# Each 512-column fp32 product in two halves in neighbouring slots, query and key products in another bank, and six batches in flight

## What was changed

Every fp32 product of the stages in `IN_TWO` (512 columns in one matmul, or four tiles of 128) is issued in two halves, in slots T and T + 1; the one who reads the result comes one slot later. Query and key products write the bank `end` in place of `front`; the wait of the first turn (`T_HN`) and of the query and value products change with that. Weights scaled by GpSimd get waits for the product that read the ones before them. The depth goes from five to six, since the last stage now has T = 203. Most T are moved by a few slots, those of the maxima (`T_MAX`) are not; the stores and loads of q_stack and k_stack come 5 to 7 slots later, the row scores one, the column scores one.

```diff
-DEPTH = 5
+DEPTH = 6
...
-T_STD0 = 8
+T_STD0 = 12
...
-T_HN = 42
-T_GATE0 = 39
-T_UZG = 46
-T_SCAN = 48
...
+T_HN = 45
+T_GATE0 = 33
+T_UZG = 47
+T_SCAN = 49
 T_X1 = 53
...
-T_HC0 = 61
...
+T_HC0 = 62
...
 T_R0 = 66
-T_K0 = 68
-T_KV0 = 70
-T_X2 = 71
-T_LN2 = 73
-T_STD2 = 75
-T_HAT2 = 76
-T_HC1 = 79
-T_Q = 80
-T_K = 81
-T_REST_Q = 80
-T_REST_K = 83
-T_PART2_Q = 83
-T_PART2_K = 85
-T_PART3_Q = 84
-T_PART3_K = 86
-T_V = 91
-T_STORE_Q = 85
-T_STORE_K = 87
-T_STACK_Q = 88
-T_STACK_K = 92
-T_GATE1 = 103
-T_ROW = 104
+T_K0 = 69
+T_KV0 = 72
+T_X2 = 75
+T_LN2 = 76
+T_STD2 = 82
+T_HAT2 = 79
+T_HC1 = 82
+T_Q = 83
+T_K = 85
+T_REST_Q = 86
+T_REST_K = 88
+T_PART2_Q = 87
+T_PART2_K = 89
+T_PART3_Q = 88
+T_PART3_K = 88
+T_V = 96
+T_STORE_Q = 92
+T_STORE_K = 93
+T_STACK_Q = 94
+T_STACK_K = 98
+T_GATE1 = 104
+T_ROW = 105
 T_MAX = 114
-T_COL = 123
+T_COL = 124
...
-T_OC = 175
-T_X3 = 179
...
-T_HC2 = 189
...
+T_OC = 177
+T_X3 = 180
...
+T_HC2 = 190
...
-T_R1 = 194
-T_K1 = 195
-T_KV1 = 197
-T_OUT = 198
...
+T_R1 = 195
+T_K1 = 197
+T_KV1 = 199
+T_OUT = 203
...
+IN_TWO = (T_UZG, T_X1, T_R0, T_K0, T_KV0, T_Q, T_K, T_V, T_X3, T_R1, T_K1, T_KV1)
+AT_ONCE = (T_HN, T_HC0, T_HC1, T_OC, T_HC2)
+assert len({*IN_TWO, *AT_ONCE, *(t + 1 for t in IN_TWO)}) == 2 * len(IN_TWO) + len(AT_ONCE)
...
+                    sp.wait_ge(s["wg1_done"], b)
...
+                    pool.wait_ge(s["out_ps"], b)
+                    pool.wait_ge(s["kv0_ps"], b)
...
+                    pool.wait_ge(s["kv1_ps"], b)
...
-                elif T == T_Q:
+                elif T == T_Q + 1:
                     act.wait_ge(s["part3_done"], 2 * b)
                     act.wait_ge(s["q_ps"], b + 1)
-                    nc.scalar.activation(qk_full[:, 0], front[:, :], ACT.Copy, scale=HD ** -0.5)\
+                    nc.scalar.activation(qk_full[:, 0], end[:, :], ACT.Copy, scale=HD ** -0.5)\
                         .then_inc(s["q_full"], 1)
                     first_part(0, b)
-                elif T == T_K:
+                elif T == T_K + 1:
                     act.wait_ge(s["k_ps"], b + 1)
-                    nc.scalar.activation(qk_full[:, 1], front[:, :], ACT.Copy).then_inc(s["k_full"], 1)
+                    nc.scalar.activation(qk_full[:, 1], end[:, :], ACT.Copy).then_inc(s["k_full"], 1)
...
-            def by_tile(dst, lhs, rhs, done):
-
-                for t in range(NT):
+            def by_tile(dst, lhs, rhs, part, done):
+
+                for t in range(2 * part, 2 * part + 2):
                     mm = pe.matmul(dst[:, P * t:P * (t + 1)], lhs[:, P * t:P * (t + 1)], rhs,
                                    start=True, stop=True)
-                mm.then_inc(s[done], 1)
+                if part == 1:
+                    mm.then_inc(s[done], 1)
+
+            def by_half(dst, lhs, rhs, part, done):
+
+                cols = slice(part * L // 2, (part + 1) * L // 2)
+                mm = pe.matmul(dst[:, cols], lhs, rhs[:, cols], start=True, stop=True)
+                if part == 1:
+                    mm.then_inc(s[done], 1)
...
-            def ffn_r(n, b, dst):
-                pe.wait_ge(s[f"mix{n}_done"], 2 * b + 1)
-                by_tile(dst, mix_r[n], ffn_w[:, n, 0], f"r{n}_ps")
-
-            def ffn_k(n, b, dst):
-                pe.wait_ge(s[f"r{n}_done"], b + 1)
-                pe.wait_ge(s[f"mix{n}_done"], 2 * (b + 1))
-                pe.matmul(dst[:, :], ffn_w[:, n, 1], mix_k[n], start=True, stop=True).then_inc(s[f"k{n}_ps"], 1)
+            def ffn_r(n, b, dst, part):
+                if part == 0:
+                    pe.wait_ge(s[f"mix{n}_done"], 2 * b + 1)
+                by_tile(dst, mix_r[n], ffn_w[:, n, 0], part, f"r{n}_ps")
+
+            def ffn_k(n, b, dst, part):
+                if part == 0:
+                    pe.wait_ge(s[f"r{n}_done"], b + 1)
+                    pe.wait_ge(s[f"mix{n}_done"], 2 * (b + 1))
+                by_half(dst, ffn_w[:, n, 1], mix_k[n], part, f"k{n}_ps")
...
-                    pe.wait_ge(s["k_full"], b)
+                    pe.wait_ge(s["hc1_done"], b)
                     pe.wait_ge(s["hn_done"], b + 1)
                     turn4(h_norm, front, "hn_ps")
...
-                elif T == T_Q:
-                    pe.wait_ge(s["hc1_done"], b + 1)
-                    pe.matmul(front[:, :], wq_sb[:, :], h_ch[1][:, 1:],
-                              start=True, stop=True).then_inc(s["q_ps"], 1)
-                elif T == T_K:
-                    pe.wait_ge(s["q_full"], b + 1)
-                    pe.matmul(front[:, :], wk_sb[:, :], h_ch[1][:, 1:],
-                              start=True, stop=True).then_inc(s["k_ps"], 1)
-                elif T == T_V:
-                    pe.wait_ge(s["kv1_done"], floor0(b - 2))
-                    for i in range(NQ):
+                elif T in (T_Q, T_Q + 1):
+                    if T == T_Q:
+                        pe.wait_ge(s["kv1_done"], floor0(b - 2))
+                        pe.wait_ge(s["hc1_done"], b + 1)
+                    by_half(end, wq_sb[:, :], h_ch[1][:, 1:], T - T_Q, "q_ps")
+                elif T in (T_K, T_K + 1):
+                    if T == T_K:
+                        pe.wait_ge(s["q_full"], b + 1)
+                    by_half(end, wk_sb[:, :], h_ch[1][:, 1:], T - T_K, "k_ps")
+                elif T in (T_V, T_V + 1):
+                    if T == T_V:
+                        pe.wait_ge(s["k_full"], b + 1)
+                    for i in range(NQ // 2 * (T - T_V), NQ // 2 * (T - T_V + 1)):
                         for half in range(2):
                             mm = pe.matmul(end[HP * (1 - half):HP * (2 - half), HP * i:HP * (i + 1)],
                                            h_ch[1][:, 1 + HP * i:1 + HP * (i + 1)],
                                            wv_sb[:, HP * half:HP * (half + 1)], start=True, stop=True)
-                    mm.then_inc(s["v_ps"], 1)
+                    if T == T_V + 1:
+                        mm.then_inc(s["v_ps"], 1)
...
-                elif T == T_K1:
-                    ffn_k(1, b, end)
-                elif T == T_KV1:
-                    pe.wait_ge(s["ksq1_done"], b + 1)
-                    pe.wait_ge(s["wg1_done"], b + 1)
-                    by_tile(end, k_sq[1], wv_g1[:, :], "kv1_ps")
+                elif T in (T_R1, T_R1 + 1):
+                    ffn_r(1, b, end, T - T_R1)
+                elif T in (T_K1, T_K1 + 1):
+                    ffn_k(1, b, end, T - T_K1)
+                elif T in (T_KV1, T_KV1 + 1):
+                    if T == T_KV1:
+                        pe.wait_ge(s["ksq1_done"], b + 1)
+                        pe.wait_ge(s["wg1_done"], b + 1)
+                    by_tile(end, k_sq[1], wv_g1[:, :], T - T_KV1, "kv1_ps")
...
-                if k == 3:
+                if k == 4:
...
-                elif T == T_X1 + 1:
+                elif T == T_X1 + 2:
```

More of the change, by code:

```diff
@@ L50 @@
 PERIOD = NG * SLOTS
-DEPTH = 5
+DEPTH = 6
 T_LOAD = 0
 T_LN0 = 5
-T_STD0 = 8
+T_STD0 = 12
 T_HAT0 = 13
 T_MOD = 26
[L57 to L61, removed]
-T_HN = 42
-T_GATE0 = 39
-T_UZG = 46
-T_SCAN = 48
+T_H = 26
+T_SQ = 31
+T_SUM = 34
+T_RMS = 37
+T_XH = 46
+T_HN = 45
+T_GATE0 = 33
+T_UZG = 47
+T_SCAN = 49
 T_X1 = 53
 T_LN1 = 56
-T_STD1 = 59
-T_HAT1 = 59
-T_HC0 = 61
-T_DIFF0 = 62
-T_MIX0 = 64
-T_R0 = 66
-T_K0 = 68
-T_KV0 = 70
-T_X2 = 71
-T_LN2 = 73
-T_STD2 = 75
-T_HAT2 = 76
-T_HC1 = 79
-T_Q = 80
-T_K = 81
-T_REST_Q = 80
-T_REST_K = 83
-T_PART2_Q = 83
-T_PART2_K = 85
-T_PART3_Q = 84
-T_PART3_K = 86
-T_V = 91
-T_STORE_Q = 85
-T_STORE_K = 87
-T_STACK_Q = 88
-T_STACK_K = 92
-T_GATE1 = 103
-T_ROW = 104
+T_STD1 = 58
+T_HAT1 = 60
+T_HC0 = 62
+T_DIFF0 = 63
+T_MIX0 = 65
+T_R0 = 66
+T_K0 = 69
[20 more added lines that the diff above has]
+T_ROW = 105
 T_MAX = 114
-T_COL = 123
+T_COL = 124
 T_PV0 = 136
-T_PV1 = 138
+T_PV1 = 137
 T_PV2 = 139
-T_PV3 = 141
+T_PV3 = 139
 T_PV4 = 142
 T_PV5 = 144
-T_PV6 = 146
+T_PV6 = 145
 T_PV7 = 148
@@ L107 @@
 T_TURN = 151
-T_LOAD_GB = 164
-T_OC = 175
-T_X3 = 179
[L111 to L114, removed]
-T_HC2 = 189
-T_DIFF1 = 190
-T_MIX1 = 192
-T_R1 = 194
-T_K1 = 195
-T_KV1 = 197
-T_OUT = 198
+T_LOAD_GB = 160
+T_OC = 177
+T_X3 = 180
+T_LN3 = 183
+T_STD3 = 184
+T_GATE2 = 192
+T_HAT3 = 187
+T_HC2 = 190
+T_DIFF1 = 190
+T_MIX1 = 194
+T_R1 = 195
+T_K1 = 197
+T_KV1 = 199
+T_OUT = 203
 assert T_OUT < PERIOD * DEPTH
@@ L694, in stage @@
                     nc.scalar.activation(hn_ch[:, :], front[:, :], ACT.Copy).then_inc(s["hn_copied"], 1)
-                elif T == T_UZG:
+                elif T == T_UZG + 1:
                     if isinstance(b, int) and b == 0:
@@ L706, in stage @@
                     to_channels(0, b, front)
-                elif T == T_R0:
+                elif T == T_R0 + 1:
                     ffn_r(0, b, front)
-                elif T == T_K0:
+                elif T == T_K0 + 1:
                     ffn_k(0, b, front)
@@ L712, in stage @@
                     to_channels(1, b, front)
-                elif T == T_Q:
+                elif T == T_Q + 1:
```

(63 more changed lines are left out.)

## The program it belongs to

```python
# block 0
h = layernorm(x) * (1 + ca) + sa
xn = rmsnorm(h, w_norm)
u, z, g = split(xn @ W_in + b_in, 3)              # 32 channels each
ut, dt = tanh(u @ W_x + b_x), sigmoid(z @ W_dt + b_dt)
hs = scan(lambda s, i: (1 - dt_i) * s + dt_i * ut_i)   # along 512 tokens
x = x + ga * (h + (hs * sigmoid(g)) @ W_out + b_out)
h = layernorm(x) * (1 + cb) + sb
x = x + gb * ffn(h)
# block 1
h = layernorm(x) * (1 + ca) + sa
q, k, v = h @ Wq.T, h @ Wk.T, h @ Wv.T            # 16 heads of 8 channels
sim = causal(q @ k.T / sqrt(8))                   # 512 x 512 for each head
e = exp(sim - max(sim))
attn = e / (sum(e) + exp(denom_bias))
x = x + ga * ((attn @ v) @ Wo.T + bo)
h = layernorm(x) * (1 + cb) + sb
x = x + gb * ffn(h)
# ffn: xr, xk mix each token with the one before it
# r = sigmoid(xr @ W_r.T); k = relu(xk @ W_k.T) ** 2; out = r * (k @ W_v.T)
```

## Baseline

| | us |
|---|---|
| median of 3 runs | 540.36 (537.18 to 540.79) |
| profiled execution | 535.92 |
| span of its trace | 534.1 |
| PE busy | 435.0 (81%) |
| PE weight loads | 255.5 (48%) |
| DVE busy | 381.0 (71%) |
| ACT busy | 288.4 (54%) |
| POOL busy | 234.0 (44%) |

### Its profile

One profiled execution on the slowest core, in us unless ns is written; L12 is line 12 of the kernel. 1 busy time (PEld: TensorE's weight loads), 2 busy tenths in 40 slices (PEclk: granted clock), 3 DMA queues, 4 the chain that ended last, 5 costly groups with the idle time before them and its releaser, 6 DMA issues.

```text
span 534.1 us, 15173 instructions
## 1 busy us (share of the span) xinstructions
PE 435.0 (81%) x6066; PEld 255.5 (48%) x6066; DVE 381.0 (71%) x1061; ACT 288.4 (54%) x523; POOL 234.0 (44%) x366
## 2 busy tenths in 40 slices
PE   7587567867897979688978896889888968978986
PEld 4465244344444544455445444554555534544465
DVE  5755447697859897998798979986898648765232
ACT  1021601475675467657755776578556745654611
POOL 3223833554562566456835673668153404201110
PEclk9699977699889899999988999999899969978899
DMA  5200380055026302540273026302720371100010
GB/s 140 79 21 1 104 104 24 23 134 102 3 72 127 65 2 65 134 86 3 79 133 72 4 76 134 73 5 90 114 35 3 116 107 18 25 7 2 2 26 21
DMA packets 40772, 32.45 MB, mean 61 GB/s; under 512 B 7157, under 2 KB 39414, under 8 KB 40702
## 3 DMA queue, kind: packets, MB, share of 16 engines
q1 hardware_dynamic: 36782, 29.18, 25.5%
q10 hardware_dynamic: 3920, 2.31, 2.2%
HBM read 19.43 MB, written 11.56 MB: 58 GB/s over the span
## 4 chain that ended last, share of the span: by engine, by line
PE 37%; DVE 28%; issue 12%; POOL 12%; ACT 4%; DMA 3%; SPq 2%; POOLq 0%; DVEq 0%; ACTq 0%
DVE row_max L1149 8%; PE pv_bank L873 7%; PE row_bank L831 5%; PE col_bank L849 5%; POOL rstd L481 4%; PE end L776 3%; DVE stats L1001 3%; PE front L776 2%; DVE x_hat L1016 2%; PE front L958 2%; PE front L770 2%; PE front L962 2%; SPq L348 2%; PE end L770 2%; DVE feed L1198 2%
## 5 line engine op out<-in xcount | busy, mean ns | idle before, releaser
L1149 DVE TENSOR_REDUCE row_max<-row_bank 128x1 f32<-128x384 f32 (+3 forms) x448 | 184.4, 453 | 75.0 <-PE row_bank L814 74.0
L687 ACT ACTIVATE probs<-col_bank 128x512 f32<-128x512 f32 x288 | 166.5, 594 | 88.1 <-PE col_bank L814 86.2
L831 PE MATMUL row_bank<-k_stack,q_stack 48*64 48x512 bf16 (+7 forms) x1024 | 120.3, 311 | 23.6 <-DVE row_max L1149 17.0
L849 PE MATMUL col_bank<-q_stack,k_stack 51*64 51x512 bf16 (+7 forms) x1024 | 117.9, 307 | 14.3 <-DMA q_stack<-max_rows 7.9
L873 PE MATMUL pv_bank<-probs,v_aug 128*32 128x256 f32 (+3 forms) x1536 | 97.4, 352 | 0.0
L831 PEld LDWEIGHTS row_bank<-k_stack,q_stack 48*64 48x64 bf16 x1024 | 39.7, 109 | 104.9 <-DVE row_max L1149 64.0
L814 PE MATMUL row_bank<-mask_row,identb 64*64 64x128 bf16 (+1 forms) x576 | 65.0, 222 | 0.0
L814 PE MATMUL col_bank<-mask_col,identb 64*64 64x128 bf16 (+1 forms) x576 | 64.2, 219 | 0.0
L849 PEld LDWEIGHTS col_bank<-q_stack,k_stack 51*64 51x64 bf16 x1024 | 39.0, 107 | 31.3 <-ACT probs L687 10.8
L481 POOL TENSOR_TENSOR rstd<-var_eps,neg_half 128x4 f32<-128x4 f32 x32 | 36.8, 1151 | 18.4 <-DVE var_eps L1010 16.0
L873 PEld LDWEIGHTS pv_bank<-probs,v_aug 128*32 128x32 f32 x1536 | 33.0, 110 | 21.0 <-issue 6.8
(11 more groups left out here) (161 smaller groups left out, 749.0 us busy)
## 6 DMA issues: line engine op xcount, KB each, us to landing
k_stack<-k_parts SPq DMA_DIRECT2D x14, 384.0 KB, 8.1
q_parts<-qk_part SPq DMA_DIRECT2D x8, 384.0 KB, 2.5
q_stack<-q_parts SPq DMA_DIRECT2D x16, 192.0 KB
k_parts<-qk_part SPq DMA_DIRECT2D x7, 384.0 KB, 2.6
mod<-mod_rows SPq DMA_DIRECT2D x8, 320.0 KB, 3.3
x_in<-in_L_attn_x SPq DMA_DIRECT2D x8, 256.0 KB, 2.9
q_stack<-q_parts SPq DMA_DIRECT2D x16, 128.0 KB
q_stack<-max_rows SPq DMA_DIRECT2D x128, 3.0 KB
```

The costliest lines, as they stand in the source:

```text
L687: nc.scalar.activation(probs[:, g % 2, k], col_bank[(g + k) % 2][:, :], ACT.Exp)\
L831: pe.matmul(dst[row:row + HP, c0:c0 + size], q_stack[row:row + HALF, q, t, HP * i:HP * (i + 1)], k_stack[row:row + HALF, q, t, 0:size], st ...
L849: pe.matmul(dst[HP - row:2 * HP - row, c0:c0 + size], k_stack[row:row + KB, q, t, HP * i:HP * (i + 1)], q_stack[row:row + KB, q, t, HP * i:L],
L1149: op = nc.vector.tensor_reduce(dst[:, pair, i:i + 1], src[:, c0:c0 + HP * (i + 1)], AX_X, ALU.max)
```

## Timing with the edit

Change in run time: +10.4%.

The changed kernel takes 596.37 us (median of 6 runs, 591.0 to 602.56) against 538.82 us for the kernel before (6 runs): 1.104 times the time before, 95% interval 1.099 to 1.109. The profiled execution took 602.56 us. The trace used here is of an execution near the top of that range; its waits are read from it, not its last per cent.

What follows compares the result with a forecast made beforehand. TensorE, VectorE and the row loop were taken to bound one another. From 540.4 us, -14 (halves), +17 (key stack wait), +2 (first batch) and -3 (column scores) gave 542.4 us; predicted 542 us, range 524 to 557.

Steps and rivals of the forecast that it cites:

- the term of 17 us: First row products of a batch: waiting for k_stack, issued behind the maxima loads, stalls 2 to 3 us a period, +17 us.
- The gain from the halves: Slots with a whole 512-column product: splitting returns 2 us of 7.5 us PE idle in each of seven periods, -14 us.
- the added weight loads: TensorE, split products: the extra weight loads overlap and cost little; no separate size given.
- +2 us: First batch: ACT issues the key stack behind the value copy, now behind the second batch's out product, +2 us.
- -3 us: Last groups: one slot more between maxima loads and column scores gives back about 3 us.
- The other side: Stacks land in 6 us, halves recover 3 us a period, stall under 1 us: 526 us; chance of faster 0.33.

## Review

### Why the prediction was wrong

The main cause of the 10 per cent is the place of the k_stack load. It was moved from slot 12 to slot 18 of the period, in SyncE's queue behind the four maxima loads of slot 17. In seven of eight periods TensorE waits for it before the first row product of the batch, 32.6 us in total, and after each wait it runs at half clock for 7 to 13 us, 75 us in total. With that load one slot earlier, ahead of the maxima loads, and nothing else changed, the kernel took 552.8 us in place of 596.4 us (1.028 and not 1.104 times the time before). The same move of this load alone in the kernel before made it 1.060 times as long, with waits of 32.5 us in all and 33 us at half clock behind them.

**The wait was foreseen, in the right place, and sized too small.** The forecast said that k_stack would be issued behind the maxima loads and that the first row product would wait 2 to 3 us for it, +17 us over seven periods. Six of the waits were 4.4 to 5.3 us long and the last 3.1 us, 32.6 us in all. The load was not later than thought: counted from the first maxima load, the forecast had it there after 11.25 us (346 less 334.75 us), and the row product that waits for it starts 10.6 to 11.6 us behind. It was TensorE that came sooner. Before, it reached the first row product 5.57 us behind the first maxima load (340.32 less 334.75 us). The forecast made that 8.25 us (343 us), for one slot more and for the value product and the output turn now lying between. In the trace it is 6.25 us (259.05 less 252.80 us; 5.7 to 6.3 us in six of the seven periods): the added slot and work cost 0.7 us there and not 2.7 us.

**The clock was left out of the sum: this is the step that failed most.** The forecast priced a wait at its own length, and the term of 17 us came to about 41 us (1.104 less 1.028 times the time before). In the trace TensorE is idle from 259.05 to 263.88 us and the granted clock then is 0.50 (1.2 in place of 2.4 GHz) from 264 to 272 us, where the first pair of row products takes 0.64 us for 0.40 us. TensorE is busy 8.00 of these 8 us, VectorE 4.48 and ScalarE 3.14, so it is what the others wait for. With 40 matmuls of unused result in each of these waits, and the load as late as before, the clock stayed at 1.00 behind it and the kernel took 561.5 us: 1.045 for 1.104 times before. So about 32 us of the 57 us are the half clock; with the waits gone as well another 9 us come back. These 9 us are net of a lower clock: 0.885 to 0.893 with the load put ahead, 0.914 and 0.918 with TensorE kept busy. The Trainium skill, "TensorE: Matmul & The Clock Gate", section "HAM oscillation — how this bites in real kernels", tells of the same pattern, a wait for a transfer in each turn of a loop behind which the clock is down again each time; this case's trace agrees, with seven such waits, a first pair of products of 0.63 or 0.64 us behind each, and a mean clock of 0.827 for 0.922.

The price could be read before the change. The first batch's row product waited then too, for q_stack, and was slow (TensorE's timeline of the kernel before, then the windows):

```profile
79.41 0.64 PE L831 MATMUL row_bank<-k_stack,q_stack 48*64 48x512 bf16 x2 [4.81 <-DMA q_stack<-q_parts]
```

```profile
79.41:85.40 5.99, 5.99 (x30) 3.41 (x30) 3.37 (x7) 0.60 (x1) 2.52 (x2) 0.50 0.16 56
```

A wait of 4.81 us, and 6 us of full work at half clock behind it.

**The gain from the halves was not there.** The forecast took 2 us a period, 14 us in all, because TensorE's idle time (7.5 us a period) was laid to slots with a whole product. With the k_stack load put ahead, the kernel takes 552.8 us with halves and 554.1 us with whole products, no difference outside the intervals. TensorE's idle time was no measure of what an even spread gives back. The kernel with whole products waited longer for the maxima loads at its column scores, 24.3 us and not 10.6 us; in the stretch of the row products PE was busy 376.5 us with halves and 351.6 us with whole products, part of it by a lower clock (0.87 for 0.89). The forecast had the added weight loads cost little, but splitting itself adds on TensorE: at full clock a query product of 1.12 us became two halves of 0.67 and 0.70 us. Before, DVE's idle time of 1.27 us behind the query product was real; that its neighbouring slots had no room for the other half is likely, but was not shown.

**The two small terms were about right.** +2 us was forecast for the first batch, because its k_stack load is issued later, and 4.2 us came: the first row product starts at 83.6 for 79.4 us and waits 4.9 us for k_stack, where it waited 4.8 us for q_stack. -3 us was forecast for the waits of the last groups' column scores on the maxima loads, and these fell from 7.9 to 5.0 us. Behind the last row product 43.4 us pass in place of 46.9 us; that the extra slot ahead of the column scores is the reason was not tested by itself.

**The range.** Its upper end of 557 us left 15 us above the sum, and the load's term alone was short by 24 us. The other side was argued only towards faster; there was no case in which a wait costs more than its length.

**What stays open.** 2.8 per cent (about 15 us) is left with the load put ahead. The 2.03 us waits behind three tanh of ScalarE, and the half clock behind them, are not it: with TensorE kept busy there the clock rose to 0.911 and the time stayed at 552.7 us, and the column scores waited 24.7 us for the maxima loads, for 10.6 us. Spreading the tanh over three slots made it worse, 564.9 us. Both stacks are stored and loaded 5 to 7 slots later than before, close to the first use, so that with either order something behind in the queue comes late; that this is the rest is argued and not shown, as no kernel was run with both loads at their old distance and the other changes kept. By the traces about half of it is lost early: SyncE's third issue of maxima loads starts at 121.21 us before. It starts at 129.38 us with the load ahead and whole products, whose span is 20.0 us longer, and at 129.19 us with halves and TensorE kept busy behind the tanh, whose span is 15.3 us longer. From 100 to 110 us the clock is 0.50 in both, for 0.85 before. No run tests what does this. On transfers the Trainium skill, "DMA: Bandwidth & Descriptors", section "Issuing engines are not separate DMA queues", says that all, whichever engine started them, run on the same 16 DMA engines and interleave; the traces are in line with it: k_stack lands 6.2 to 6.6 us after issue where it goes out 5 us or more behind the last q_stack load, and 7.6 to 8.1 us after where it goes out right behind it (medians of each trace).

### What to carry to other kernels

Read each engine's queue as a list in order: a transfer moved by one slot can pass behind four others whose data come late, and then it is late whatever its own data do. Price a wait of TensorE at its length and add the slow stretch behind it, read from an earlier such wait in the trace's granted clock; here that was the larger part. The time to the first use decides how long such a wait is: one slot more and two products were forecast to add 2.7 us to it, and added 0.7 us.

### What was not expected of the hardware

Idle matmuls with unused results made a kernel faster by 5 per cent: 40 of them, 4.54 us in a wait of about that length, kept the granted clock at 1.00. But a higher mean clock is no gain by itself: with 18 of them behind the tanh it was 0.902 to 0.919 in four executions, for 0.878 to 0.893 without, and the time the same.
